# Two layers of a graph and expert network: forming node rows and dispatching them in one pass

**Trace summary.** One profiled execution on the slowest core, in us unless ns is written; L12 is line 12 of the kernel. 1 busy time (PEld: TensorE's weight loads), 2 busy tenths in 40 slices (PEclk: granted clock), 3 DMA queues, 4 the chain that ended last, 5 costly groups with the idle time before them and its releaser, 6 DMA issues. The chain is left out here.

```text
span 4314.6 us, 77176 instructions
## 1 busy us (share of the span) xinstructions
PE 3291.4 (76%) x18935; PEld 2528.7 (59%) x18936; DVE 2391.3 (55%) x5998; ACT 897.5 (21%) x2636; POOL 2290.8 (53%) x2253
## 2 busy tenths in 40 slices
PE   5378787878788885699951666666666699978999
PEld 5245454545454475699940444444444389978998
DVE  6677787878887374577764444444444362222222
ACT  0123233333333151122210000000000024432332
POOL 0177777777776447444452777777777600120111
PEclk9689898989899975899975777777777699989999
DMA  2644444454544175222247333333333532321221
GB/s 100 204 126 128 130 128 132 127 133 127 134 129 113 64 209 193 62 65 63 63 150 257 106 105 106 106 106 106 106 106 106 93 116 92 109 89 53 55 55 45
DMA packets 448051, 485.07 MB, mean 112 GB/s; under 512 B 184553, under 2 KB 360730, under 8 KB 447066
## 3 DMA queue, kind: packets, MB, share of 16 engines
q0 software_dynamic: 106192, 274.75, 21.5%
q1 hardware_dynamic: 218352, 107.07, 9.9%
q10 hardware_dynamic: 123290, 100.72, 7.8%
HBM read 388.51 MB, written 93.76 MB: 112 GB/s over the span
## 5 line engine op out<-in xcount | busy, mean ns | idle before, releaser
L1763 POOL DMA_INDIRECT e_rows<-xn,e_rec x832 | 917.8, 1103 | 474.7 <-DMA e_rec<-rec 240.5
L1844 PE MATMUL e_pa<-e_rows,e_pick 128*128 x1928 | 712.8, 526 | 516.7 <-DVE e_pick L1788 507.3
L1763 POOL DMA_INDIRECT e_rows<-y,e_rec x868 | 823.4, 949 | 356.1 <-issue 212.9
L1844 PEld LDWEIGHTS e_pa<-e_rows,e_pick 128*128 128x128 f32 x1928 | 461.2, 259 | 767.9 <-issue 697.1
L1844 PE MATMUL e_pa<-e_msg,e_pick 128*128 128x256 f32 x1856 | 582.6, 440 | 203.0 <-DVE e_msg L1784 201.6
L1844 PEld LDWEIGHTS e_pa<-e_msg,e_pick 128*128 128x128 f32 x1856 | 346.7, 208 | 413.7 <-DVE e_msg L1784 243.7
L1788 DVE TENSOR_SCALAR e_pick<-node_ids,e_rec 128x128 f32 x964 | 296.1, 372 | 474.9 <-SPq L1719 265.7
L2244 PE MATMUL x_po<-w,x_ht 128*128 x1744 | 403.1, 379 | 0.0
L952 POOL DMA_INDIRECT xs<-g_rows,g_place x147 | 141.6, 963 | 456.3 <-DVE g_place L797 374.4
L1541 ACT ACTIVATE so_pick_lo<-iota,so_minus_lo 128x128 bf16<-128x128 f32 x832 | 249.8, 388 | 613.0 <-PE so_py L1556 435.5
L1833 PE MATMUL e_pe<-w_edge,e_attr 64*128 64x256 f32 x1856 | 355.1, 462 | 2.1 <-DVE so_moved L1090 2.1
(11 more groups left out here) (305 smaller groups left out, 4825.5 us busy)
## 6 DMA issues: line engine op xcount, KB each, us to landing
e_attr<-in_attr_pairs ACTq DMA_DIRECT2D x464, 64.0 KB
x_x<-xs SPq DMA_DIRECT2D x56, 258.0 KB
e_rows<-y,e_rec POOLq DMA_INDIRECT x868, 2.7
x_x<-xs SPq DMA_DIRECT2D x106, 130.0 KB
so_ids<-ids_src ACTq DMA_DIRECT2D x64, 208.0 KB
e_rows<-xn,e_rec POOLq DMA_INDIRECT x832
m_r<-ys SPq DMA_DIRECT2D x14, 896.0 KB
w<-in_L_ffn_Wd ACTq DMA_DIRECT2D x8, 1024.0 KB, 5.4
```

Of the source, the lines that this page charges most:

```text
L1763: pool.indirect_dma_start(out=rows[:, u, k], out_offset=None, in_=table, in_offset=bass.IndirectOffsetOnAxis(ap=rb[:, u, k, row_word:row_w ...
L1844: last = nc.tensor.matmul(pa[u % 2][:, 0:D], pick[:, u % 2, k], moving, start=k == 0, stop=k == PAIR - 1)
```

**Starting point.**

| what | before |
|---|---|
| time, median of 3 | 4315.94 us |
| the profiled execution's own time | 4316.41 us |
| its span | 4314.6 us |
| mean granted TensorE clock | 0.853 |
| busy share of the span: TensorE, VectorE, GpSimd, ScalarE | 76%, 55%, 53%, 21% |
| `finish_graph`, first load to last sum | 1516.4 to 1576.7 us |
| first layer's `gate_dispatch`, first normalised tile to last | 1583.6 to 1677.7 us |
| `second_graph`, first load to last bias sum | 3447.6 to 3551.6 us |
| second layer's `gate_dispatch`, first normalised tile to last | 3563.1 to 3834.8 us |

**Reference program.**

```python
# x: (6250, 256); 106250 edges src -> dst
x = x + L0_gnn(layernorm(x))    # h = relu(agg @ W_rel + b + xn @ W_root); batchnorm(h) + xn @ W_res
x = x + L0_ffn(layernorm(x))    # top 2 of 8 experts by x @ Wg + bg; gelu(x @ W1[e] + b1[e]) @ W2[e] + b2[e]
x = x + L1_gnn(layernorm(x))    # h7 = norm-weighted segment sum of (x @ W) + b; relu(h7 @ W1 + b1) @ W2 + b2
x = x + L1_ffn(layernorm(x))    # H = gelu(x @ W1 + b1); probs = softmax(H @ Wg + bg); best expert: probs * (H @ Wd[e] + bd[e])
```

**Modification.**

`finish_graph` and `second_graph` go away as phases. Their work becomes two classes, `FirstRows` and `SecondRows`, whose step functions `gate_dispatch` calls at the head of each of its own steps. The front part runs 7 steps (first layer) or 13 steps (second layer) ahead of the gate part, which normalises a row once its inverse deviation is there. The first layer still stores `x1`, from the buffer that is scattered later; the second layer's `x3` is neither stored nor loaded. `select` is packed in fewer steps (pieces 1 and 2 together, 4 and 5 together). In the second layer the PSUM buffers of both parts are single (`pz`, `pb`, `po`, `pt`, and two of `ph` for four). Expert weights now lie in the memory of the aggregates, so their loads start only after the front part's last tile, one each step. The scatter of sorted edge units moves: the 6 groups beside `finish_graph` and the 3 beside the following rows pass go to the first layer's `experts`, which now has 24 groups for 15.

```diff
+CHOICE = ((0,), (1, 2), (3,), (), (4, 5), (), ())
+COUNTED = 3
...
-def finish_graph(c, name, x_in, h_t, scale, shift, xn_t, w_res, ident, mv, x_out, beside=None):
...
-def second_graph(c, name, x_in, agg, dinv_b, w, b, w1, b1, w2, b2_row, ident, mv, x_out):
...
+class FirstRows:                       # LAG = 7; the operations of finish_graph, and for each tile also
...
+        t = s - 6                      # scalar_step
+            nc.scalar.activation(self.sd[:, t:t + 1], self.mv[:, t, 1:2], ACT.Sqrt, bias=self.eps[:, 0:1]).then_inc(self.root, 1)
...
+        t = s - 5                      # vector_step
+            nc.vector.bn_aggr(self.mv[:, t], self.st[:, t % 4]).then_inc(self.moments, 1)
+        t = s - 7
+            nc.vector.reciprocal(self.rs[:, t:t + 1], self.sd[:, t:t + 1]).then_inc(self.inverse, 1)
...
+class SecondRows:                      # LAG = GROUP + 6
...
+        self.pz = c.ps(ctx, name + "_pz", [P, KD, P])
+        self.pb = c.ps(ctx, name + "_pb", [P, KD, P])
+        self.po = c.ps(ctx, name + "_po", [P, 512])
...
+    def tensor_step(self, pe, s):
+        t = s
+            if t >= 1:
+                pe.wait_ge(self.scaled, t)
+            for k in range(KD):
+                last = nc.tensor.transpose(self.pz[:, k], self.agg[:, k, t * P:(t + 1) * P], self.ident[:])
+            last.then_inc(self.turned, 1)
+        t = s - 1
+            pe.wait_ge(self.scaled, t + 1)
+            if t >= 1:
+                pe.wait_ge(self.relued, t)
...
+                    last = nc.tensor.matmul(self.pb[:, m], self.w_both[:, k, m * P:(m + 1) * P], self.z[:, t % 2, k], ...)
+            last.then_inc(self.second, 1)
+        t = s - 2
+            pe.wait_ge(self.relued, t + 1)
+            if t >= 1:
+                pe.wait_ge(self.added, t)
+            for k in range(KD):
+                last = nc.tensor.matmul(self.po[:, 0:D], self.h[:, t % 2, k], self.w2[:, k], ...)
+            last.then_inc(self.third, 1)
...
+    def vector_step(self, dve, s, claim):
+        t = s
+            dve.wait_ge(self.turned, t + 1)
+            nc.vector.tensor_tensor(self.z[:, t % 2], self.pz[:], self.dinv_b[...], ALU.mult).then_inc(self.scaled, 1)
+        t = s - 3
+            dve.wait_ge(self.third, t + 1)
+            nc.vector.tensor_tensor(claim(t), self.x[:, t % SLOT], self.po[:, 0:D], ALU.add).then_inc(self.added, 1)
...
 def gate_dispatch(...):
+        front = rows_from(ctx) if rows_from is not None else None
+        ahead = 1 if front is not None and hidden_layer else 2
...
             def body(at, s):
+                if front is not None:
+                    front.vector_step(dve, s + lag, claim)
                 if now := at(1):
...
                 g, piece = divmod(s - 4 - GROUP, GROUP)
-                if s >= 4 + GROUP and g < GROUPS and piece < PIECES_OF and s < TILES + 4:
-                    select(g, piece)
+                if s >= 4 + GROUP and g < GROUPS and s < TILES + 4:
+                    for n in CHOICE[piece]:
+                        select(g, n)
...
-                n, rest = divmod(s - LATE, 3)
+                n, rest = divmod(s - LATE, 3) if front is None else (s + lag - (TILES + 1), 0)
                 if n >= 0 and not rest and n < len(late):
+                    if front is not None and n == 0:
+                        front.tables_free(act)
                     act.dma_start(*late[n]).then_inc(fetched, 16)
...
-                    units=Spread(scatter, "x0u", CHUNKS0 // UNITS))
+                    units=Spread(scatter, "x0u", SORTS))
...
-            rows_pass(..., in_order=True, beside=lambda b: scatter.part(b, "m0", SORTS))
+            rows_pass(..., in_order=True)
```

More of the change, by code:

```diff
@@ L385, in _ @@
                 pairs(pe, GROUPS, body)
-@phase
-def finish_graph(c, name, x_in, h_t, scale, shift, xn_t, w_res, ident, mv, x_out, beside=None):
[L394 to L495, removed]
@@ new lines, with __init__, sync_step, scalar_step @@
+class FirstRows:
+    LAG, KEPT = 7, 8
+    def __init__(self, c, ctx, name, x_in, h_t, scale, shift, xn_t, w_res, spare, ident, mv, eps, x_out):
+        self.c, self.x_in, self.h_t, self.scale, self.shift = c, x_in, h_t, scale, shift
+        self.xn_t, self.w_res, self.ident, self.mv, self.eps, self.x_out = xn_t, w_res, ident, mv, eps, x_out
+        self.x = c.sb(ctx, name + "_x", [P, SLOT, D], FP32)
+        self.za, self.zb = (tile[:].rearrange("p u (k n) -> p u k n", n=P) for tile in spare)
+        self.st = c.sb(ctx, name + "_st", [P, 4, 6], FP32)
+        self.sd = c.sb(ctx, name + "_sd", [P, TILES], FP32)
+        self.rs = c.sb(ctx, name + "_rs", [P, TILES], FP32)
+        self.pr = [c.ps(ctx, f"{name}_pr{u}", [P, KD, P]) for u in range(2)]
+        self.po = [c.ps(ctx, f"{name}_po{u}", [P, KD, P]) for u in range(2)]
+        self.loaded = [c.sem(f"{name}_loaded{u}") for u in range(SLOT)]
+        self.stored = [c.sem(f"{name}_stored{u}") for u in range(self.KEPT)]
+        self.scaled = c.sem(name + "_scaled")
+        self.residual = c.sem(name + "_residual")
+        self.summed = c.sem(name + "_summed")
+        self.turned = c.sem(name + "_turned")
+        self.added = c.sem(name + "_added")
+        self.stats = c.sem(name + "_stats")
+        self.moments = c.sem(name + "_moments")
+        self.root = c.sem(name + "_root")
+        self.inverse = c.sem(name + "_inverse")
+        self.passed = c.sem(name + "_passed")
+    def sync_step(self, sp, s):
+        if s < TILES:
+            if s >= SLOT:
+                sp.wait_ge(self.added, s - (SLOT - 1))
+            sp.dma_start(self.x[:, s % SLOT], tile_rows(self.x_in, s)).then_inc(self.loaded[s % SLOT], 16)
+    def scalar_step(self, act, s, own):
+        nc = self.c.nc
+        t = s
+        if t < TILES:
+            if t >= 2:
+                act.wait_ge(self.summed, t - 1)
+                act.sem_inc(self.passed, 1)
+            for m in range(KD):
+                last = nc.scalar.activation(self.za[:, t % 2, m], self.h_t[:, m, t * P:(t + 1) * P], ACT.Identity,
+                                            bias=self.shift[:, m:m + 1], scale=self.scale[:, m:m + 1])
+            last.then_inc(self.scaled, 1)
+        t = s - 4
+        if 0 <= t < TILES:
+            act.wait_ge(self.added, t + 1)
+            act.sem_inc(self.passed, 1)
+            act.dma_start(tile_rows(self.x_out, t), own(t)).then_inc(self.stored[t % self.KEPT], 16)
+        t = s - 6
+        if 0 <= t < TILES:
+            act.wait_ge(self.moments, t + 1)
+            act.sem_inc(self.passed, 1)
+            nc.scalar.activation(self.sd[:, t:t + 1], self.mv[:, t, 1:2], ACT.Sqrt, bias=self.eps[:, 0:1]).then_inc(self.root, 1)
+    def tables_free(self, act):
+        act.wait_ge(self.scaled, TILES)
+        act.sem_inc(self.passed, 1)
+        act.wait_ge(self.residual, TILES)
+        act.sem_inc(self.passed, 1)
+    def scalar_finish(self, act):
+        for u in range(self.KEPT):
+            act.wait_ge(self.stored[u], 16 * ((TILES + self.KEPT - 1 - u) // self.KEPT))
+    def tensor_start(self, pe):
+        pass
+    def tensor_step(self, pe, s):
+        nc = self.c.nc
+        t = s
+        if t < TILES:
+            if t >= 2:
+                pe.wait_ge(self.summed, t - 1)
@@ L657, in _ @@
-            straight(pe, TILES, 3, body)
+                    last = nc.tensor.matmul(self.pr[t % 2][:, m], self.w_res[:, k, m * P:(m + 1) * P], self.xn_t[:, k, t * P:(t + 1) * P],
+                                            start=k == 0, stop=k == KD - 1)
+            last.then_inc(self.residual, 1)
+        t = s - 2
+        if 0 <= t < TILES:
+            pe.wait_ge(self.summed, t + 1)
+            if t >= 2:
+                pe.wait_ge(self.added, t - 1)
+            for k in range(KD):
+                last = nc.tensor.transpose(self.po[t % 2][:, k], self.zb[:, t % 2, k], self.ident[:])
+            last.then_inc(self.turned, 1)
@@ new lines, in ready, with __init__, sync_step, scalar_step @@
+    def ready(self, dve, t):
+        dve.wait_ge(self.inverse, t + 1)
+        dve.wait_ge(self.stored[t % self.KEPT], (t // self.KEPT) * 16 + 16)
+class SecondRows:
+    LAG = GROUP + 6
+    def __init__(self, c, ctx, name, x_in, agg, dinv_b, w, b, w1, b1, w2, b2_row, ident, mv, eps):
+        self.c, self.x_in, self.agg, self.dinv_b, self.w, self.b, self.w1, self.b1 = c, x_in, agg, dinv_b, w, b, w1, b1
+        self.w2, self.b2_row, self.ident, self.mv, self.eps = w2, b2_row, ident, mv, eps
+        self.x = c.sb(ctx, name + "_x", [P, SLOT, D], FP32)
+        self.z = c.sb(ctx, name + "_z", [P, 2, KD, P], FP32)
+        self.h = c.sb(ctx, name + "_h", [P, 2, KD, P], FP32)
+        self.st = c.sb(ctx, name + "_st", [P, 2 * GROUP, 6], FP32)
+        self.sd = c.sb(ctx, name + "_sd", [P, TILES], FP32)
+        self.rs = c.sb(ctx, name + "_rs", [P, TILES], FP32)
+        self.w_t = c.sb(ctx, name + "_w_t", [P, KD, D], FP32)
+        self.w_both = c.sb(ctx, name + "_w_both", [P, KD, D], FP32)
```

(196 more changed lines are left out.)

312 lines of the change are left out of this document (103 added, 209 removed).

**Forecast.** The prediction had VectorE's work and TensorE's clock set the first pass's step, and TensorE bind both parts of the second layer. Terms of -12, -4 and +14 us summed to -2 us: 4314 us, range 4282 to 4346 us.

**Effect.** Slower: a run takes 1.6% more time than it did.

The changed kernel takes 4387.68 us (4381.91 to 4393.5, four runs) against 4316.65 us for the kernel before (4315.54 to 4318.11, four runs): 1.0163 times as long, 95% interval 1.0147 to 1.0179. It is about 71 us slower.

A forecast was written before the change was run, and what follows sets the result against it.

The forecast's parts named there:

- 12 us gained in the first layer's pass: First layer's rows and dispatch merged: about 214 us instead of 226 us from the first load.
- 4 in the rows pass behind its experts: Rows pass after the first layer's experts: 21 small scatters leave a DMA-bound phase, an estimated 4 us gained.
- 14 lost in the second layer's pass: Second layer's rows and dispatch: 22 us lost to stalls, 8 us gained between the old phases, net 14 us lost.
- The sum of the first pass: First layer's rows and dispatch: about 160 us to the front's last tile plus 55 to 60 us, about 214 us.
- forecast step of 3.1 to 3.5 us: First layer's merged pass, per step: 3.1 us if TensorE keeps its clock, 3.5 us if granted in part.
- tail of 55 to 60 us: First layer, after the front's last tile: choosing the last group, its scatters and the late weight loads, 55 to 60 us.
- The danger named for the first layer: Merged first pass: TensorE stays at clock 0.50, work per tile some 4.5 us, kernel about 4355 us, a clear loss.
- stalls of 5 us in each of four groups: Second layer: third product waits for VectorE's sum behind the choice; 5 us per group, 22 us lost with little elsewhere.
- The seam's 8 us: Second layer, between the old phases: TensorE's 10.4 us of idle time goes, less a small load's barrier, 8 us gained.
- The case for a clear gain: Whole kernel: first pass at 3.1 us a step and second-layer stalls half as long, about 4288 us.

**Why the prediction was wrong.**

The main causes of the 71 us are two waits, one in each layer. In the first layer, rows are formed straight into a ring that the scatters must have emptied, and VectorE waits 70.7 us for it. In the second, the third product has one PSUM buffer, whose release stands behind the choice of experts on VectorE; TensorE waits 17.2 us and is granted a lower clock (0.90 over the second layer's pass without its ends, for 0.98 once the choice stands behind the sum). With the first wait mostly removed the kernel took 4326.72 us instead of 4387.68 us, with the second removed 4345.75 us. With both removed the merged kernel took 4291.17 us, 0.9933 times the kernel before (0.9916 to 0.9950).

The forecast was 4314 us: 12 us gained in the first layer's pass, 4 in the rows pass behind its experts, and 14 lost in the second layer's pass. Two of its steps failed. The sum of the first pass had no term for waiting on the ring, and the second layer's stalls were priced at their own length, with nothing for the clock.

**The first layer's pass, forecast 12 us shorter, came out 23 us longer (262.1 us for 239.3 us).** The sum had VectorE's work, TensorE's clock and the tail, but no term for the ring. The forecast did not ask when a place in the ring is needed and when it comes free. The change had cut the ring from 4 groups of 7 tiles to 3 and claims a place 5 steps earlier. The place is now needed two steps after the choice of the group that holds it, and 14 scatters 1.26 us apart need 17.6 us. How much a ring of 4 groups would have given back by itself was not tried. With the wait taken for each tile's scatters instead of a whole group's, and all else kept, VectorE's waits fell from 70.7 to 18.6 us, the pass to 206.8 us, and the kernel by 61 us to 4326.72 us. Without most of the ring's wait the change is thus worth 32 us there, more than the 12 us forecast. The forecast step of 3.1 to 3.5 us was too long: with the ring released by tile the 49 tiles start 2.46 us apart (1517.5 to 1635.5 us). Its tail of 55 to 60 us was too short: from the last tile's scaling to the end of the scatters are 77 us (the last eight scatters start at 1702.3 us and are 1.26 us apart, so they end at about 1712 us).

**The danger named for the first layer, TensorE staying at 1.2 GHz, was not the cause.** The granted clock in that stretch was 0.68 over 261 us in the changed kernel, above the 0.62 of before, and TensorE was busy for only 130.9 of the 261 us. The 4355 us given for that danger do not follow from the forecast's own terms either: 4.5 us for each of 49 tiles, where 160 us had stood for all of them, adds 60 us to 4314 us.

**The second layer's waits were forecast well, what they bring was left out.** Forecast were stalls of 5 us in each of four groups, because the third product waits for a sum that stands behind the choice on VectorE, 22 us with a little elsewhere. The trace has 14 such waits with 17.2 us. But the second layer's stretch grew by 56.7 us and not by 14: TensorE was busy for 44.1 us longer with the same work (439.0 for 394.9 us), and the forecast had no term for that. After TensorE stood still for 2.08 us, its next 32 hidden-layer instructions took 5.60 us instead of 3.74 us, and the granted clock of the two 20 us around it was 0.88 and 0.84 instead of 1.00. With the choice moved behind the sum on VectorE, the same instructions kept TensorE busy 30.8 us less and idle 16.7 us less. So the price of the waits was almost three times the waits in this pair of traces; in the pair of kernels that also release the ring by tile, moving the choice shortened the stretch by 31.3 us (492.7 to 461.4 us), 13.4 us of them busy time. Not all of the slow spells need a wait: the kernel before has 32 hidden-layer instructions in 6.06 us with no standstill of TensorE ahead of them. Giving the third product a second buffer, with the choice left ahead, took the kernel to 4345.15 us, 1.0041 times the kernel before (1.0027 to 1.0055), about as moving the choice did (4345.75 us, 1.0055 times, 1.0038 to 1.0072): the loss needs both, the single buffer and the long work ahead of its release. The Trainium skill, TensorE: Matmul & The Clock Gate, section "A second HAM failure mode: psum-queue depth-cycling", says of a kernel that cycles through PSUM banks, there in bf16, that frequent short idle gaps between groups of matmuls make the clock swing between its two levels, and that throughput is lost between the bursts. This fp32 trace agrees (32 instructions in 5.60 and in 3.74 us, 11 us apart).

**The seam's 8 us were not gained.** The forecast counted on TensorE no longer idling between the two phases. These 10.4 us of idle time did go. But with one buffer for the third product each tile's step is longer where the front part runs alone, 2.25 us for 1.95 us of before, since the product starts behind the sum of the same step; with two buffers the step took 1.97 us. With the choice moved the stretch stays 9.2 us above the kernel before, and with the buffer doubled 3.7 us. The two buffers are thus worth 5.5 us beyond moving the choice; what makes up the last 3.7 us was not tried.

**The rows pass behind the first layer's experts.** Forecast to gain 4 us from the small scatters moved away; it went from 134.5 us (last expert scatter to first edge product, 2215.2 to 2349.7 us) to 132.3 us. The sign was right and the size half. The experts, which took these scatters, kept their time (459.5 and 460.5 us).

**The case for a clear gain** was given as 4288 us, with a first pass at 3.1 us a step and half of the second layer's stalls. The kernel with the choice moved and the ring released by tile measured 4291.17 us, but that this is near is luck. The forecast's own terms give about 4295 us for that case (8 us less in the first pass, 11 us less of stalls). And they were met by other amounts: with both edits the first pass gained 32 us and not about 20, by a step of about 2.5 us and a longer tail, and the second layer's pass lost 11.5 us, not 3.

**What to carry to other kernels.**

When two phases are merged so that the first writes straight into the buffers of the second, compare for each ring the step in which a place is claimed with the step in which its last reader starts, and release by the tile instead of by the group: this alone moved 61 us here. When an engine that must not stall has one buffer, list what the releasing engine does ahead of the release in the same step; moving 2 us of side work behind it was about as good as a second buffer (1.0055 and 1.0041 times the kernel before). Price a wait of TensorE with what the clock takes after it, here 13 to 31 us of extra busy time for 17 us of waits.

**What the runs showed of the hardware.**

In the changed kernel the granted clock was low behind a standstill of 2.08 us in TensorE's otherwise full stream: the four instructions right behind it took 2.04 us against 1.10 us for the same four 12 us later, and the products stayed slow into the following 5.60 us group. The same four ran in 1.10 us right behind a standstill of 1.58 us. A standstill is not the only thing that a fall of the clock followed: in the kernel before, the second layer's 14 counting products took 2.40 us and the 32 hidden-layer instructions behind them 6.06 us, with no idle time of TensorE. What the standstills cost is not fixed. Two kernels with the same instructions in that stretch and 17.2 and 17.3 us of such waits had TensorE busy 439.0 and 424.2 us; without the waits it was busy 403.3 to 410.8 us in three kernels.
